# The bias row of a projection as three bf16 parts on three partitions, in a two-layer graph attention kernel

**Profile.** The page is one execution under the profiler, slowest core; times in us unless marked ns, Lnnn a source line. Parts: engine busy times, 40 slices in busy tenths (PEclk is TensorE's granted clock), DMA queues, the critical chain, the costliest instruction groups (busy, mean ns, idle before and its releaser), DMA issues.

```text
span 498.9 us, 5673 instructions
## 1 busy us (share of the span) xinstructions
PE 277.4 (56%) x1506; PEld 193.7 (39%) x1506; DVE 314.6 (63%) x870; ACT 157.2 (32%) x352; POOL 239.6 (48%) x383
## 2 busy tenths in 40 slices
PE   0338676447755865886898875230004535595680
PEld 0226443335433543654556543120003423373450
DVE  3997988999978996996836620300014345677773
ACT  6433745325343334233221222000010022535322
POOL 7453746572478574478461335777742726000000
PEclk9859785969566995797755975575555957676796
DMA  8886567275277233154022002444431424101001
GB/s 308 266 266 233 213 206 262 57 284 169 97 198 228 109 88 107 43 135 125 1 68 84 12 24 67 112 112 112 112 78 28 113 60 109 45 1 43 21 1 47
DMA packets 24484, 57.94 MB, mean 116 GB/s; under 512 B 6560, under 2 KB 14880, under 8 KB 22400
## 3 DMA queue, kind: packets, MB, share of 16 engines
q0 software_dynamic: 10032, 31.77, 22.9%
q1 hardware_dynamic: 14416, 25.76, 14.9%
HBM read 53.19 MB, written 4.33 MB: 115 GB/s over the span
## 4 chain that ended last, share of the span: by engine, by line
PE 20%; another core or an unknown queue 16%; DVE 12%; issue 7%; POOL 3%; ACT 3%; DVEq 0%; ACTq 0%; POOLq 0%
PE e_po L1313 10%; PE e_pj L1328 2%; DVE e_weighted L1566 2%; PE e_pj L1326 1%; PE e_po L1297 1%; ACT e_sel_edges L1109 1%; DVE e_stats L1342 1%; PE e_pt L1222 1%; PE e_pq L1257 1%; POOL e_ring L965 1%; DVE e_y L1352 1%; DVE e_y L1589 1%; DVE e_y L1587 1%; POOL e_rstd L983 1%
## 5 line engine op out<-in xcount | busy, mean ns | idle before, releaser
L1313 PE MATMUL e_po<-e_weighted,e_sel_edges 128*128 128x264 f32 x312 | 100.9, 483 | 17.1 <-DVE e_weighted L1566 13.7
L965 POOL DMA_INDIRECT e_ring<-table,e_col_i x78 | 74.0, 948 | 45.2 <-DVE e_weighted L1566 22.3
L965 POOL DMA_INDIRECT e_ring<-in_kv,e_col_i x78 | 77.9, 998 | 34.6 <-issue 20.6
L1313 PEld LDWEIGHTS e_po<-e_weighted,e_sel_edges 128*128 128x128 f32 x312 | 73.2, 243 | 38.9 <-DVE e_weighted L1566 19.3
L1109 ACT COPY e_sel_edges<-e_pt 128x512 f32<-128x512 f32 (+3 forms) x45 | 23.6, 524 | 98.2 <-remote 53.3
L1222 PE MATMUL e_pt<-e_identb,e_sel_rows 128*128 128x128 bf16 x156 | 21.4, 273 | 44.9 <-ACT e_sel_edges L1109 31.1
L1566 DVE TENSOR_TENSOR e_weighted<-e_ring,e_pc 128x528 f32<-128x528 f32 (+1 forms) x55 | 35.6, 684 | 14.6 <-PE e_po L1313 9.5
L1257 PE MATMUL e_pq<-e_parts,e_sel_rows 128*128 128x256 bf16 x234 | 43.7, 351 | 1.0 <-DVE e_prod L1510 1.0
L1297 PE MATMUL e_po<-e_mean_row,e_diagonal 128*128 128x264 f32 x64 | 24.4, 474 | 35.3 <-issue 21.4
L1381 DVE MAX8 e_raw<-e_vals 128x8 bf16<-128x256 bf16 (+1 forms) x88 | 41.5, 513 | 1.0
L1222 PEld LDWEIGHTS e_pt<-e_identb,e_sel_rows 128*128 128x128 bf16 x156 | 14.1, 120 | 54.3 <-issue 52.5
(11 more groups left out here) (184 smaller groups left out, 534.0 us busy)
## 6 DMA issues: line engine op xcount, KB each, us to landing
e_adj<-in_adj SPq DMA_DIRECT2D x16, 1024.0 KB
table<-e_hx SPq DMA_DIRECT2D x16, 136.0 KB
e_ring<-in_kv SPq DMA_DIRECT2D x1, 2112.0 KB, 13.1
out<-e_prod SPq DMA_DIRECT2D x16, 128.0 KB, 1.7
e_ring<-in_kv,e_col_i POOLq DMA_INDIRECT x78
e_ring<-table,e_col_i POOLq DMA_INDIRECT x78
e_xres<-in_x SPq DMA_DIRECT2D x2, 512.0 KB
e_xres<-in_x SPq DMA_DIRECT2D x3, 256.0 KB, 12.0
```

The lines of the kernel that those rows point to most:

```text
L965: nc.gpsimd.indirect_dma_start(out=rings[layer][:, q % RING[layer], :], out_offset=None, in_=kv if layer == 0 else table, in_offset=bass.I ...
L1313: nc.tensor.matmul(po[n % 2][:, 0:CV], sel_edges[:, (layer * plan.n_chunks + q) % TURNED, :], weighted[:, b % 3, j * CV:(j + 1) * CV], sta ...
```

**Timings so far.**

| | before |
|---|---|
| median of 3 runs | 498.96 us (497.28 to 499.59) |
| profiled execution, its own time | 500.55 us |
| its span | 498.9 us |
| granted TensorE clock, mean | 0.714 |
| PE busy | 277.4 us (56%) |
| DVE (VectorE) busy | 314.6 us (63%) |
| ACT (ScalarE) busy | 157.2 us (32%) |
| POOL (GpSimd) busy | 239.6 us (48%) |

**Reference program.**

```python
x = _layernorm(x + L0(x, x2, v, adj))              # layer one, masked attention
h = (x @ W_w.T + W_b).reshape(n, H, D)             # the projection; W_b is the bias
s_src = einsum('bhd,d->bh', h, a[:D]);  s_dst = einsum('bhd,d->bh', h, a[D:])
e = where(adj == 0, -1e9, leaky_relu(s_src[:, None] + s_dst[None], 0.2))
x = _layernorm(x + elu(einsum('ijh,jhd->ihd', softmax(e, axis=1), h)))
```

**Patch.** The bias row lies on three partitions instead of one. A new stage on GpSimd, `split_b`, turns the three equal float32 rows into three bf16 parts, one to a partition: all three are rounded to bf16, the rounded value is taken off partitions 1 and 2, it is rounded again and taken off partition 2, and rounded once more. The projection then uses one bf16 matmul of three rows of ones by the three parts. The parts lie in `w_sb`, which is free by then. The bias is loaded three times, and `project` stands in the list with 1.6 us in place of 2.0.

```diff
-            put("PE", 2.0, rank - 0.2, ("project", k), ...
+            put("PE", 1.6, rank - 0.2, ("project", k), ...
     put("ACT", 0.7, 0.0, ("copy_w",), ("sum_w",))
+    put("POOL", 1.7, 0.0, ("split_b",), ("copy_w",))
...
+        w_flat = w_sb[0:3].rearrange("p k c -> p (k c)")
+        b_less = w_flat[:, 0:CX]
+        b_parts = w_flat[:, CX:CX + CX // 2].bitcast(BF16)
+        onesb = w_flat[:, CX + CX // 2:CX + CX // 2 + P // 2].bitcast(BF16)
+        less = w_flat[:, 2 * C - 2:2 * C]
-        b_row = sb("e_b_row", [1, CX])
+        b_row = sb("e_b_row", [3, CX])
...
-            sp.dma_start(b_row[:, 0:CV]..., w_b...).then_inc(s("w_loaded"), 16)
+            for p in range(3):
+                sp.dma_start(b_row[p:p + 1, 0:CV]..., w_b...).then_inc(s("w_loaded"), 16)
...
+                elif stage[0] == "split_b":
+                    pool.wait_ge(s("w_ready"), 3)
+                    own.did(nc.gpsimd.tensor_scalar(less[:, 0:1], part_no[0:3, :], 0.5, -1.0, ALU.is_gt, ALU.mult))
+                    own.did(nc.gpsimd.tensor_scalar(less[:, 1:2], part_no[0:3, :], 1.5, -1.0, ALU.is_gt, ALU.mult))
+                    own.did(nc.gpsimd.memset(onesb, 1.0))
+                    for j in range(2):
+                        own.did(nc.gpsimd.tensor_copy(b_parts, b_row[:]))
+                        own.wait()
+                        own.did(nc.gpsimd.tensor_scalar(b_less, b_parts, less[:, j:j + 1], None, ALU.mult))
+                        own.wait()
+                        own.did(nc.gpsimd.tensor_tensor(b_row[:], b_row[:], b_less, ALU.add))
+                        own.wait()
+                    nc.gpsimd.tensor_copy(b_parts, b_row[:]).then_inc(s("bias_split"), 1)
...
-                    nc.scalar.copy(b_row[:, CV:CX], pj[0:1, 4 * H:6 * H]).then_inc(s("w_ready"), 1)
+                    nc.scalar.copy(b_row[:, CV:CX], pj[0:3, 4 * H:6 * H]).then_inc(s("w_ready"), 1)
...
-                        last = nc.tensor.matmul(pj[0:1, 4 * H:6 * H], b_col[:, o:o + 1], a_diag[:, o, :], start=(o == 0), stop=(o == 1))
+                        last = nc.tensor.matmul(pj[0:3, 4 * H:6 * H], b_col[:, o:o + 1].to_broadcast([P, 3]), a_diag[:, o, :], start=(o == 0), stop=(o == 1))
...
-                    nc.tensor.matmul(pj[:, 0:CX], ones[0:1, :], b_row[:], start=True, stop=False)
+                    if k == 0:
+                        pe.wait_ge(s("bias_split"), 1)
+                    nc.tensor.matmul(pj[:, 0:CX], onesb, b_parts, start=True, stop=False)
```

More of the change, by code:

```diff
@@ L321, in tile_stages @@
             put("ACT", 0.45, rank - 0.3, ("copy_norm", k), ("turn_norm", k), ("project", k - 2) if k >= 2 else None, frees="pt")
-            put("PE", 2.0, rank - 0.2, ("project", k), ("copy_norm", k), ("evac", k - 1) if k else ("copy_mean", 0))
+            put("PE", 1.6, rank - 0.2, ("project", k), ("copy_norm", k), ("evac", k - 1) if k else ("copy_mean", 0))
             put("ACT", 0.5, rank - 0.3, ("evac", k), ("project", k), ("store", k - 2) if k >= 2 else None, ("spread", k - 2) if k >= 2 else None)
@@ L892, in _ @@
                 sp.dma_start(w_ext[:, k, 0:CV].rearrange("p (h e) -> p h e", e=D1)[:, :, 0:D], wT[k * P:(k + 1) * P, :].rearrange("p (h d) -> p h d", d=D)).then_inc(s("w_loaded"), 16)
-            sp.dma_start(b_row[:, 0:CV].rearrange("p (h e) -> p h e", e=D1)[:, :, 0:D], w_b.rearrange("(a h d) -> a h d", a=1, d=D)).then_inc(s("w_loaded"), 16)
+            for p in range(3):
+                sp.dma_start(b_row[p:p + 1, 0:CV].rearrange("p (h e) -> p h e", e=D1)[:, :, 0:D], w_b.rearrange("(a h d) -> a h d", a=1, d=D)).then_inc(s("w_loaded"), 16)
             for h in range(H):
@@ L1225, in _ @@
                     pe.wait_ge(s("const_ready"), N_CONST)
-                    pe.wait_ge(s("w_loaded"), 16 * (6 + 2 * H))
+                    pe.wait_ge(s("w_loaded"), 16 * (8 + 2 * H))
                     for k in range(2):
```

**Estimate beforehand.** From 225 us to layer two TensorE was taken to carry much of the chain. The bias matmul's 7.0 us there shrink to about 1.3, at most 5.7 gained, 4 counted after waits: 495 us, range 490.5 to 500.5 us.

**Effect.** Run time went down by 2.5%.

| | before | after |
|---|---|---|
| median | 498.66 us (497.28 to 499.59) | 486.03 us (485.53 to 486.80) |
| ratio, 95% interval | | 0.975 (0.972 to 0.978) |
| profiled execution, its own time | 500.55 us | 485.67 us |
| its span | 498.9 us | 482.5 us |
| granted TensorE clock, mean | 0.714 | 0.765 |

The change gained 12.6 us. In what follows a ratio is not the quotient of two medians: it leaves out executions that are over 1.5% above the fastest of their kernel, which the medians keep unless the text says otherwise.

What follows compares the result with a forecast made beforehand.

Steps and rivals of the forecast that it cites:

- The price of the matmul: Layer-one projections: one bf16 bias matmul of 280 columns takes about 0.23 us, replacing two passes of 1.23 and 1.27 us.
- the last projection: Last projection before layer two: its shorter bias matmul gives its 1.0 us outright, while waits can swallow earlier visits.
- The gain of 4 us for the matmul: Bias matmul on the whole chain: 4 us gained in all, since waits for VectorE or GpSimd can swallow earlier visits.
- the 5.7 us: Upper limit of the gain: the bias matmul's 7.0 us on the chain, some six visits, shrink to about 1.3 us.
- The split on GpSimd: New GpSimd stage from 35.5 us: seven passes and three small ones, 3.5 to 5.5 us, nearly fitting idle time until 40.67.
- The flags: Pens' flags on GpSimd: a microsecond late if the split spills over, far from the path that sets the end.
- The two extra loads of the bias: Two more small bias loads, early in the kernel: can hold back the weight sums a little.
- an unlucky order: Reordered queues of every engine: a stall or two of 3 to 4 us each; with a lower clock, near 502 us.
- less dense TensorE work: TensorE after the change: may be granted a lower clock; together with an unlucky order, an end near 502 us.

Runs made afterwards that it cites:

- the first ones alone: Changed kernel with the projection's estimate at 1.6 us for tiles 0 to 4 only and 2.0 us for the rest: 494.86 us, ratio 0.995.

**Why the time fell by three times the forecast.**

The forecast was 495 us, 4 us faster, with 490.5 to 500.5 us as range; measured was 486.03 us, 12.6 us faster. The direction was right, the size was not, and the time lies below the range.

**Main cause.** The change has two halves of about the same size, of which the prediction counted one: the shorter matmul, and the new order in which every engine takes its work, made by the estimate of 1.6 us in place of 2.0. With the shorter matmul in the old order the kernel took 494.51 us; with the new order and the old float32 matmul, 494.57 us; before took 499.15 us on that chip. Each alone gives 4.6 us by the medians (2.8 to 6.5 us and 2.6 to 11.1 us by the intervals of the ratios). With both it took 486.03 us, and 486.66 us in a second measurement, so with the other half in place each is worth about 8 us, compared across chips. The two sizes alone add up to 9.2 of the 12.6 us.

**The price of the matmul held in a row of them, and nearly on the chain.** It was put at 0.23 us at the low clock; with the bias matmul issued five times in a row, the last takes 0.23 us there and 0.12 us at the high one. A single one in the changed kernel held the chain for 0.22 us at the high clock and 0.34 and 0.39 us in the last two projections, so the last projection gave 0.9 us (1.27 to 0.39 us) where 1.0 us was forecast. The Trainium skill, TensorE: Matmul & The Clock Gate, in its section "Wait — 56ns, not 53.3ns?", has back-to-back bf16 matmuls of N columns start N divided by the clock apart, plus about 2.5 ns at 2.4 GHz; an estimate from this is 233 ns for 280 columns at 1.2 GHz and about 119 ns at 2.4 GHz. The 0.23 and 0.12 us agree. The gain of 4 us for the matmul also held in the order for which it was worked out: 4.6 us. In the new order it is 8.5 us by the medians (494.57 to 486.03 us), above the 5.7 us that the prediction had as the most, though the four executions with the new order and the float32 matmul lie as far apart as 489.93 and 496.06 us.

**The split on GpSimd was sized too small but cost nothing that shows.** The estimate was 3.5 to 5.5 us; it took 6.7 us, because the pass that multiplies the bf16 row takes 1.0 us and the last copy 1.37 us. The flags began 1.8 us later. In the kernel with the shorter matmul and the old order, which has the split too, the last projection began at 291.78 us in the fastest of its ten executions, against 297.67 us before. The two extra loads of the bias were not seen either: the last row copy began at 35.4 us instead of 35.3 us.

**The step that failed: the new order was booked as a risk alone.** The prediction said that an unlucky order could cost "3 to 4 us each" for a stall or two, and gave it no size in the other direction. On its own it took 4.6 us off, and 8.5 us where the shorter matmul was in place (494.51 to 486.03 us). That gain stands as nothing in the prediction's sum. No row bore out a one-sided risk: nothing in the profile before told which way 48 moved stages of TensorE would go. The order before was not a good one. VectorE waited for TensorE's queries for 3.46 us before 253.12 us and for 4.44 us before 259.43 us, with TensorE busy at a granted clock of 0.50 from 250 to 265 us. VectorE's timeline of before shows it:

```profile
253.12 0.69 DVE L1510 TENSOR_TENSOR e_prod<-e_pq,e_ring 128x512 f32<-128x512 f32 x1 [3.46 <-PE e_pq L1257]
...
259.43 1.03 DVE L1510 TENSOR_TENSOR e_prod<-e_pq,e_ring 128x512 f32<-128x512 f32 x2 [4.44 <-PE e_pq L1257]
```

In the new order the queries of group 5 stand ahead of the projections of tiles 10 and 11, and those two waits are gone. They are not a plain saving: with the new order and the float32 matmul VectorE waits once for 5.28 us at that place, behind both projections, and with the bf16 matmul for 2.41 us:

```profile
260.18 0.35 DVE L1549 SCALAR_TENSOR_TENSOR e_top<-e_pens,e_pc,e_run 88x128 f32<-88x128 bf16 x1 [5.28 <-PE e_pc L1284]
```

```profile
256.17 0.35 DVE L1571 SCALAR_TENSOR_TENSOR e_top<-e_pens,e_pc,e_run 88x128 f32<-88x128 bf16 x1 [2.41 <-PE e_pc L1304]
```

What is left over is read between fixed points: from the norm of tile 5 to that of tile 12, with the 16 tiles counted from 0 in the order of work, VectorE did the same work in 99.3 us instead of 105.0 us with the float32 matmul, and in 95.4 us instead of 102.7 us with the bf16 one. Which of the later moves carries the gain is not settled. That the first ones alone do not is shown: with them the kernel took 494.86 us. That the estimate means nothing in itself is shown too: 1.4 us, further from 2.0 than 1.6 is, gave 493.77 us.

**The clock went the other way.** The prediction feared that less dense TensorE work would be granted a lower clock. The mean went from 0.714 to 0.765. The Trainium skill, TensorE: Matmul & The Clock Gate, Part 1, describes a gate that leaves the clock at half or lets it through at full, depending on TensorE's own activity; the rows agree on two levels, with the same four float32 passes at 1.21 us and at 2.23 us. From the norm of tile 5 to that of tile 12 the clock went from 0.72 to 0.79 with the new order alone, to 0.77 with the matmul alone and to 0.87 with both. From the norm of tile 11 to that of tile 12 it was 0.68 with the new order and the float32 matmul, and the stretch took 21.29 us; it was 1.00 with the bf16 matmul, and the stretch took 15.99 us. Only 1.0 us of TensorE's 6.0 us less of busy time there is the bias matmuls' own. What made the clock fall in the one is open. A wait of 1.67 us stood before the fall, but in the changed kernel a wait of 1.56 us, and in all only 1.3 us of work in 4 us, left the clock at full.

**Whether the halves do more together than apart is not shown.** The medians leave 3.4 us beyond the sum of the halves. The intervals of the halves add up to 5.5 to 17.6 us, and the whole change has 11.1 to 13.9 us, so a plain sum fits as well. In the profiled executions the last projection began 5.4 us earlier with the new order alone, 5.9 us earlier with the matmul alone and 12.7 us earlier with both, which leaves 1.4 us; the spans, 4.5, 11.8 and 16.4 us shorter, leave 0.1 us, though the execution with the matmul alone was the fastest of its ten. For more than a sum speaks the kernel with the bias matmul issued five times in the new order: 495.96 us against 486.66 us, so TensorE's time is worth 9.3 us in the new order, and the whole float32 matmul was worth 4.6 us in the old one. But that kernel lost most of its time before the norm of tile 5, 7.0 us behind the changed kernel there, with a clock of 0.57 against 0.81 between 150 and 176 us. So where TensorE sinks to half its clock differs between kernels, and no run held the clock fixed.

**What to carry to other kernels.**

Where a static list fixes every queue from estimated times, changing an estimate is a second change. Make the kernel with the estimate alone and the kernel with the new code alone before believing a price, and give the order's effect a range on both sides: here three estimates around one code ran at 486, 494 and 494.5 us. Try a few estimates on purpose, since the number that fits best need not be the real duration.

Time taken off TensorE may come with a higher granted clock, and then the same instructions get shorter too: here 1.0 us less of bias matmuls stood beside 5.0 us less in the other instructions of one stretch. That is a thing to look for and not to count on, since the cause of the clock's fall is not known here. Look at the granted clock of the stretch, not of the span, and compare stretches that hold the same instructions, since an order that moves work makes one stretch shorter and another longer.

**What was not expected of the hardware.**

- The levels of the clock moved whole stretches, not single rows: the same twenty float32 sums took 7.67 us in one kernel and 4.99 us in the other.
- GpSimd's addition was no cheaper on 3 partitions than on 128: adding 280 float32 elements on each of 3 partitions took 0.76 us, and the addition of 264 on each of 128 partitions took 0.77 us on average before. A multiplication of 3x280 elements from bf16 to float32 took 1.01 us, while the copy from float32 to bf16 took 0.41 us, and 1.37 us once.
- The new order seems to scatter less with the bf16 matmul, seven of eight executions within 1.3 us (485.53 to 486.80, the eighth 493.23), than the old order with it, 490.26 to 495.35 us in nine and 498.73 us in the tenth.
- TensorE stood 1.18 and 1.56 us within 3 us and kept the full clock in one kernel; after the same two waits in another (1.17 and 1.56 us) the clock was at half.
